# The depthwise convolution of two FFN chunks on four 64x64 tiles of TensorE, with half of their channels swapped

### What does this kernel compute?

```
def bit_linear(x, w):                       # x rounded to 8 bits per row, w rounded to -1, 0, 1
    xq = act_quant(x); wq = weight_quant(w)
    return einsum('bsd,hd->bsh', xq, wq)
h = bit_linear(layernorm(h1), w1)           # 256 -> 1024 channels
h = conv1d(h, conv_w, padding 1, groups=1024) + conv_b   # three taps for each channel
h = silu(h)
out = h1 + bit_linear(h, w2)                # 1024 -> 256
```

### What was edited?

Chunk 6 is convolved by TensorE as well, so its taps on ScalarE, VectorE and GpSimd go. The channels of the last two chunks are laid out on the host so that the upper half of chunk 6 and the lower half of chunk 7 have changed places before SiLU. Each tap is now four f32 matmuls with 64x64 diagonal weights, one for each pair of a row half h and a column half n, into banks 2 and 3. ScalarE copies both chunks and applies SiLU to both from PSUM. Chunk 2's expansion moves behind the one that needed its bank, into the next `feed`.

```diff
-VC = HC - 1
+VC = HC - 2
-SIDE = (2, 3, 4, 5, 6)
+SIDE = (2, 3, 4, 5)
...
-        tap_diag = sb("tap_diag", [P, 3, P], F32)
+        tap_diag = sb("tap_diag", [P, 2, 3, 64], F32)
...
             def convolve(b):
-                pe.wait_ge(s["p_copied"], b + 1)
+                pe.wait_ge(s["p_copied"], 2 * b + 2)
...
-                o = bank[VC % 4]
-                nc.tensor.matmul(o[:, :], tap_diag[:, 1, :], p_copy[:, :], start=True, stop=False)
-                nc.tensor.matmul(o[:, 1:T], tap_diag[:, 0, :], p_copy[:, 0:T - 1], start=False, stop=False)
-                nc.tensor.matmul(o[:, 0:T - 1], tap_diag[:, 2, :], p_copy[:, 1:T],
-                                 start=False, stop=True).then_inc(s["conv_psum"], 1)
+                for k in (1, 0, 2):
+                    o_cols, p_cols = ((1, T), (0, T), (0, T - 1))[k], ((0, T - 1), (0, T), (1, T))[k]
+                    for n in range(2):
+                        for h in range(2):
+                            rows = slice(64 * h, 64 * (h + 1))
+                            mm = nc.tensor.matmul(bank[VC % 4 + h][64 * n:64 * (n + 1), slice(*o_cols)],
+                                                  tap_diag[rows, n, k, :], p_copy[n][rows, slice(*p_cols)],
+                                                  start=(k == 1), stop=(k == 2))
+                mm.then_inc(s["conv_psum"], 1)
...
             def feed(i, par):          # TensorE
-                    for c in range(3, 6):
+                    for c in range(2, 6):
                         expand(i + 2, c)
...
                     expand(i + 3, 1)
-                    expand(i + 3, 2)
...
-            def silu_last(b, r):
+            def silu_last(b, r, n):
...
-                nc.scalar.activation(pair(r, HC // 2 - 1)[:, 1, :], bank[VC % 4][:, :], ACT.Silu,
-                                     bias=cb[:, VC:HC]).then_inc(s["silu_last"], 1)
+                nc.scalar.activation(pair(r, HC // 2 - 1)[:, n, :], bank[VC % 4 + n][:, :], ACT.Silu,
+                                     bias=cb[:, VC + n:VC + n + 1]).then_inc(s["silu_last"], 1)
...
             def feed(i, par):          # ScalarE
-                    silu_last(i + 2, par)
+                    silu_last(i + 2, par, 0)
+                    silu_last(i + 2, par, 1)
                 if live[3]:
                     left_tap(i + 3, 2)
-                if live[2]:
-                    silu(i + 2, par, 3)
...
-                    copy_last(i + 3)
+                    copy_chunk(i + 3, 0)
+                    copy_chunk(i + 3, 1)
                 if live[2]:
                     copy_scale(i + 2)
                 if live[3]:
                     silu(i + 3, 1 - par, 1)
-                    if on_side(i + 3, 6):
-                        left_tap(i + 3, 6)
-                    middle_tap(i + 3, 6)
                     silu(i + 3, 1 - par, 2)
...
             def feed(i, par):          # VectorE
-                if live[2]:
-                    if not on_side(i + 2, 6):
-                        left_outer(i + 2, 6)
-                    right_outer(i + 2, 6)
...
+    def turned(a):                     # on the host, for conv_b and w2
+        last = a[VC * P:].reshape(2, 2, 64, -1).transpose(1, 0, 2, 3).reshape(a[VC * P:].shape)
+        return np.concatenate([a[:VC * P], last])
```

More of the change, by code:

```diff
@@ L26 @@
 SC = H // QH
-VC = HC - 1
+VC = HC - 2
 POOL_PAIR = 0
-SIDE = (2, 3, 4, 5, 6)
+SIDE = (2, 3, 4, 5)
 PLAIN = (0, 1)
-def on_side(b, c):
-    return c in SIDE and (b, c) != (B - 1, VC - 1)
 EMB_SCALE = 0.15
@@ L199, in build @@
         o_copy = [sb("o_copy", [P, TT, D], F32), shared]
-        tap_diag = sb("tap_diag", [P, 3, P], F32)
-        p_copy = k_blk[:, :, :, :].rearrange("p c h l -> p (c h l)")
+        tap_diag = sb("tap_diag", [P, 2, 3, 64], F32)
+        p_copy = [marks[:, :, :].rearrange("p g t -> p (g t)").bitcast(F32), k_blk[:, :, :, :].rearrange("p c h l -> p (c h l)")]
         pre = sb("pre", [P, 4, T], F32)
         side = [wa[:, :, :].rearrange("p c d -> p (c d)")[:, n * T:(n + 1) * T] for n in range(3)]
-        side += [r2[:, :], marks[:, :, :].rearrange("p g t -> p (g t)").bitcast(F32),
-                 counts[:, :, :].rearrange("p g t -> p (g t)").bitcast(F32)]
+        side += [r2[:, :]]
         top = r1[:, :]
@@ L228, in build @@
         tap_right = [sem(f"tap_right_{c}") for c in range(VC)]
-        tap_left = {c: sem(f"tap_left_{c}") for c in PLAIN + (VC - 1,)}
+        tap_left = {c: sem(f"tap_left_{c}") for c in PLAIN}
         side_ready = {c: sem(f"side_ready_{c}") for c in SIDE}
@@ L509, in expand @@
                 n, before = (c - 4, b) if c >= 4 else (c + 4, b - 1)
-                if n == VC:
-                    wait(pe, s["silu_last"], before + 1)
+                if n >= VC:
+                    wait(pe, s["silu_last"], 2 * before + n - VC + 1)
                 else:
@@ L523, in convolve @@
             def convolve(b):
-                pe.wait_ge(s["p_copied"], b + 1)
+                pe.wait_ge(s["p_copied"], 2 * b + 2)
                 if b == 0:
-                    pe.wait_ge(s["conv_ready"], 4)
-                o = bank[VC % 4]
-                nc.tensor.matmul(o[:, :], tap_diag[:, 1, :], p_copy[:, :], start=True, stop=False)
-                nc.tensor.matmul(o[:, 1:T], tap_diag[:, 0, :], p_copy[:, 0:T - 1], start=False, stop=False)
-                nc.tensor.matmul(o[:, 0:T - 1], tap_diag[:, 2, :], p_copy[:, 1:T],
-                                 start=False, stop=True).then_inc(s["conv_psum"], 1)
+                    pe.wait_ge(s["conv_ready"], 3)
+                for k in (1, 0, 2):
[7 more added lines that the diff above has]
+                mm.then_inc(s["conv_psum"], 1)
             def turn_top(b):
@@ L649, in _ @@
             expand(2, 1)
-            expand(2, 2)
             for i in range(B - 2):
@@ L657, in _ @@
             turn_top(B - 1)
-            pe.wait_ge(s["silu_last"], B)
+            pe.wait_ge(s["silu_last"], 2 * B)
             pe.wait_ge(tap_right[4], B)
@@ L830, in middle_tap, with copy_chunk @@
                 act.wait_ge(p_psum[c], b + 1)
-                wait(act, silu_ready[(c // 2 + 2) % 4], b + c // 4)
+                wait(act, silu_ready[(2, 1, 0)[c // 2]], b + c // 4)
                 nc.scalar.activation(pre[:, c % 4, :], bank[c % 4][:, :], ACT.Identity, bias=cb[:, c:c + 1],
                                      scale=cws[:, c, 1:2]).then_inc(tap_mid[c], 1)
-            def copy_last(b):
-                act.wait_ge(p_psum[VC], b + 1)
+            def copy_chunk(b, n):
+                act.wait_ge(p_psum[VC + n], b + 1)
                 wait(act, s["conv_psum"], b)
-                nc.scalar.activation(p_copy[:, :], bank[VC % 4][:, :], ACT.Copy).then_inc(s["p_copied"], 1)
+                nc.scalar.activation(p_copy[n], bank[VC % 4 + n][:, :], ACT.Copy).then_inc(s["p_copied"], 1)
             def silu(b, r, q):
@@ L845, in silu @@
                     act.wait_ge(s["wq_ready"], 2)
-                for c in range(2 * q, min(2 * q + 2, VC)):
+                for c in (2 * q, 2 * q + 1):
                     act.wait_ge(tap_right[c], b + 1)
-                    if on_side(b, c):
+                    if c in SIDE:
                         act.wait_ge(side_added[c], b + 1)
@@ L854, in silu @@
                 k = 2 * (q % 2)
-                n = min(2, VC - 2 * q)
-                nc.scalar.activation(pair(r, q)[:, 0:n, :], pre[:, k:k + n, :], ACT.Silu).then_inc(silu_ready[q], 1)
-            def silu_last(b, r):
+                nc.scalar.activation(pair(r, q)[:, :, :], pre[:, k:k + 2, :], ACT.Silu).then_inc(silu_ready[q], 1)
+            def silu_last(b, r, n):
                 if b < 2:
@@ L945, in _ @@
             middle_tap(0, 5)
-            left_tap(0, 6)
             middle_tap(0, 4)
@@ L951, in _ @@
             silu(0, 0, 1)
-            copy_last(0)
+            copy_chunk(0, 0)
+            copy_chunk(0, 1)
             silu(0, 0, 2)
-            middle_tap(0, 6)
             middle_tap(1, 0)
@@ L961, in _ @@
             layer_norm(B - 2, 1)
-            silu(0, 0, 3)
-            silu_last(0, 0)
+            silu_last(0, 0, 0)
+            silu_last(0, 0, 1)
             layer_norm(B - 2, 2)
@@ L986, in _ @@
             layer_norm(B - 1, 0)
-            left_tap(1, 6)
-            copy_last(1)
+            copy_chunk(1, 0)
+            copy_chunk(1, 1)
             layer_norm(B - 1, 1)
-            middle_tap(1, 6)
             layer_norm(B - 1, 2)
@@ L996, in _ @@
             scale_up(B - 1)
-            silu_last(1, 1)
+            silu_last(1, 1, 0)
+            silu_last(1, 1, 1)
             round_up(B - 1, 0)
-            silu(1, 1, 3)
             round_up(B - 1, 1)
@@ L1011, in _ @@
             middle_tap(2, 5)
-            copy_last(2)
+            copy_chunk(2, 0)
+            copy_chunk(2, 1)
             copy_scale(1)
-            left_tap(2, 6)
             silu(2, 0, 1)
-            middle_tap(2, 6)
             silu(2, 0, 2)
@@ L1020, in _ @@
```

(33 more changed lines are left out.)

### What did one profiled run look like?

How to read it: one execution, slowest core, us unless ns; L and a number is a source line. 1 busy time by engine, 2 the same in 40 slices (tenths; PEclk the granted TensorE clock), 3 DMA queues, 4 the chain that set the end, 5 groups by cost and what they waited for, 6 DMA issues and landing times.

```text
span 253.1 us, 4258 instructions
## 1 busy us (share of the span) xinstructions
PE 234.8 (93%) x1383; PEld 152.7 (60%) x1391; DVE 219.4 (87%) x384; ACT 208.1 (82%) x362; POOL 172.6 (68%) x162
## 2 busy tenths in 40 slices
PE   7988899999999999999999778989899898998984
PEld 4743487777777777478666344555545555464863
DVE  3888889897878787495899899999999999999976
ACT  4665865868687878899999999999999999999720
POOL 5044524588989896797658968768579584877950
PEclk9999999999999999999999999999999999999999
DMA  6900000004040404004012040040202002020144
GB/s 184 383 2 3 1 0 3 1 0 85 0 84 3 84 0 85 0 1 83 3 37 46 3 85 0 0 83 4 83 0 74 13 0 83 3 83 0 36 135 166
DMA packets 22230, 12.26 MB, mean 48 GB/s; under 512 B 17232, under 2 KB 21584, under 8 KB 21952
## 3 DMA queue, kind: packets, MB, share of 16 engines
q1 hardware_dynamic: 22208, 11.99, 17.5%
HBM read 3.60 MB, written 4.19 MB: 31 GB/s over the span
## 4 chain that ended last, share of the span: by engine, by line
PE 38%; DVE 29%; ACT 19%; issue 9%; POOL 2%; DMA 1%; ACTq 0%; DVEq 0%; SPq 0%; another core or an unknown queue 0%
DVE r L1440 11%; PE bank L421 10%; PE bank L518 9%; ACT hid L856 5%; PE bank L398 4%; ACT xn L743 4%; ACT pre L832 4%; PE bank L570 3%; PE bank L541 2%; DVE pre L1420 2%; DVE stats L1300 2%; POOL st L1078 2%; PE bank L419 2%; DVE bank L1268 2%; DVE hid_q L1482 1%
## 5 line engine op out<-in xcount | busy, mean ns | idle before, releaser
L518 PE MATMUL bank<-xs_t,w1t 128*128 128x512 f16 x256 | 60.9, 379 | 1.1 <-ACT hid L864 0.9
L1430 DVE SCALAR_TENSOR_TENSOR pre<-bank,cws,pre 128x511 f32<-128x511 f32 x56 | 39.9, 740 | 4.0 <-ACT pre L832 3.6
L1131 POOL TENSOR_TENSOR pre<-pre,wa 128x511 f32<-128x511 f32 x24 | 30.0, 1273 | 19.5 <-DVE pre L1430 19.5
L832 ACT ACTIVATE pre<-bank,cb,cws 128x512 f32<-128x512 f32 x56 | 42.6, 794 | 0.7
L518 PEld LDWEIGHTS bank<-xs_t,w1t 128*128 128x128 f16 x256 | 24.0, 98 | 30.4 <-issue 4.8
L1071 POOL TENSOR_TENSOR hid<-hid,count 128x1024 f32<-128x1024 f32 x15 | 35.1, 2357 | 7.4 <-ACT hid L721 7.4
L1440 DVE TENSOR_REDUCE r<-hid 128x512 f32<-128x4096 f32 x8 | 35.4, 4419 | 0.3 <-issue 0.3
L398 PEld LDWEIGHTS bank<-v_blk,hid 128*128 128x128 f32 x256 | 31.0, 192 | 4.9 <-DVE y_norm L1288 3.4
L856 ACT ACTIVATE hid<-pre 128x1024 f32<-128x1024 f32 (+1 forms) x32 | 33.7, 1052 | 0.3 <-POOL pre L1131 0.3
L421 PE MATMUL bank<-wp,y_t 128*128 128x256 f32 x128 | 32.0, 380 | 0.0
L398 PE MATMUL bank<-v_blk,hid 128*128 128x68 f32 x256 | 31.4, 274 | 0.5 <-DVE y_norm L1288 0.3
(11 more groups left out here) (165 smaller groups left out, 494.7 us busy)
## 6 DMA issues: line engine op xcount, KB each, us to landing
out<-h SPq DMA_DIRECT2D x7, 512.0 KB, 2.9
hid<-in_w SPq DMA_DIRECT2D x2, 1024.0 KB, 7.7
wa<-in_w_attn SPq DMA_DIRECT2D x1, 768.0 KB, 4.6
wp<-in_w_proj SPq DMA_DIRECT2D x1, 256.0 KB, 8.9
out<-h SPq DMA_DIRECT2D x1, 256.0 KB, 2.1
out<-h SPq DMA_DIRECT2D x2, 128.0 KB, 2.0
shared<-in_emb SPq DMA_DIRECT2D x1, 128.0 KB, 2.1
r<-in_ck SPq DMA_DIRECT2D x2, 64.0 KB, 2.0
```

The lines of the kernel that those rows point to most:

```text
L518: mm = nc.tensor.matmul(bank[c % 4][:, :], w1t[:, j, c * P:(c + 1) * P], xs_t[:, b, a, :, j, :], start=(j == 0 and a == 0), stop=(j == DC ...
L832: nc.scalar.activation(pre[:, c % 4, :], bank[c % 4][:, :], ACT.Identity, bias=cb[:, c:c + 1], scale=cws[:, c, 1:2]).then_inc(tap_mid[c], 1)
L1131: nc.gpsimd.tensor_tensor(pre[:, c % 4, 1:T], pre[:, c % 4, 1:T], side[SIDE.index(c)][:, 1:T], ALU.add).then_inc(side_added[c], 1)
L1430: V.scalar_tensor_tensor(pre[:, c % 4, 0:T - 1], bank[c % 4][:, 1:T], cws[:, c, 2:3], pre[:, c % 4, 0:T - 1], ALU.mult, ALU.add).then_inc( ...
```

### How fast was the old version?

| what | before |
|---|---|
| median time | 254.5 us (254.38 to 254.64) |
| time of the profiled execution | 254.88 us, span 253.1 us |
| TensorE matmul busy | 234.8 us, 93% of the span |
| VectorE busy | 219.4 us, 87% |
| ScalarE busy | 208.1 us, 82% |
| GpSimd busy | 172.6 us, 68% |
| granted TensorE clock | 1.0 of 2.4 GHz |
| chain that ended last | PE 38%, DVE 29%, ACT 19%, issue 9%, POOL 2% |
| left tap on ScalarE (L823, 128x511) | 24 of mean 695 ns |
| left tap added on GpSimd (L1131, 128x511) | 24 of mean 1273 ns |
| copy of chunk 7 (L839, 128x512), 160 to 186 us | 0.60 us |
| SiLU of chunk 7 (L864, 128x512), 160 to 186 us | 0.74 us |

### What happened to the run time?

New time over old: 1.008, so slower.

The changed kernel takes 256.52 us (median of 4 runs, 256.37 to 256.74) against 254.5 us (4 runs, 254.38 to 254.64): a ratio of 1.008, with a 95% interval of 1.0062 to 1.0097. It is 2.0 us slower, where 269 us was forecast. The profiled execution took 256.41 us, with a span of 254.6 us.

A forecast was written before the change was run, and what follows sets the result against it. The prediction took TensorE, lengthened by the convolution, as the bound: 254.5 us plus 13 for six steady sequences and 4 for the two before, less about 2 for taps leaving the tail, gives 269 us, range 250 to 277 us.

The forecast's parts named there:

- Period and prices: Steady part: one sequence takes 15.15 us; VectorE loses a right tap of 0.74 us, ScalarE a middle tap of 0.79 us.
- The convolution's cost: Convolution on TensorE: 24 instructions, only neighbouring tiles overlapping, about 13 slots of 0.43 us, 5.6 us in place of 2.6.
- The sum around it: TensorE in the steady part: 14.3 + 3.0 = 17.3 us for a sequence, 2.2 us above the present period.
- TensorE's 14.3 us: TensorE's share of each sequence before the longer convolution is added; nearly unchanged if the four tiles run together.
- The best case: Four tiles run together, VectorE's 0.74 us comes off most periods, kernel 250.5 us; chance of faster by over 0.2%: 0.30.
- the 14.4 us for a sequence: Steady part: shortest period the removed taps could give, 14.4 us at best, if TensorE's share stayed as it is.

### Why was the prediction wrong?

The measured outcome was 2.0 us slower (256.5 against 254.5 us), and the forecast was 269 us. That the side was right is luck: the cost that the forecast was built on is not there, and the one that is there it did not have.

**Main cause.** The convolution of two chunks needs a second PSUM bank, and it took bank 2, which the expansion of the next sequence's chunk 2 used right behind chunk 1. That expansion had to move behind contract, ScalarE waits 0.59 us for it at its left tap in every sequence, and a loop closes: middle and right tap of chunk 4, chunk 0, convolution, chunk 1, contract, chunk 2, left tap, and then ScalarE's work without a gap up to the next middle tap of chunk 4. It takes 15.34 us for a sequence, where 15.12 were taken before. Two edits that each aim at this loop agree: with the convolution in bank 4 and the expansion back in its place the kernel took 255.11 us, and with only two neighbours of ScalarE's order swapped, to fill the wait, 255.05 us, both with 15.10 us for a sequence. Delaying the convolution instead, by putting the copy of the scales ahead of the copies of the chunks, made it 15.73 us and 259.2 us. The prediction has no term for this wait, though the change itself moves the expansion.

**Period and prices: right.** The prediction read 15.15 us for a sequence, 0.74 us for a right tap and 0.79 us for a middle tap; 15.12 was measured over four sequences, and exactly these instructions went.

**The convolution's cost: the step that failed.** The prediction took a slot of 0.43 us (the spacing of two f32 instructions), 24 instructions, and assumed that the two instructions of one f32 matmul, being on the same tile and next to each other, let only neighbouring tiles overlap: 13 slots, 5.6 us, TensorE at 17.3 us for a sequence. The trace has six slots of four instructions each, 2.74 us. All four tiles run their first instruction together, and then all four their second, as the starts are read. The Trainium skill, in "TensorEngine Tiling (Array Packing)", section Key Properties, says that tiles work independently and that different tiles can load weights and multiply in parallel; this trace agrees, with four starts within 0.03 us. The same section says that a change of tiling mode drains TensorE; the trace is in keeping with that, with a first slot of 0.48 us and 0.55 us from the last slot's start to the next instruction, 0.17 us more in all than the six slots took before. No run changed the tiling mode alone.

**The sum around it: too low.** The prediction added the longer convolution to TensorE's 14.3 us, as if it would first fill the 0.8 us in which TensorE is idle. With plain 128x128 matmuls the convolution took 5.20 us instead of 2.57; that sum gives 14.3 + 2.6 = 16.9 us for a sequence, and 17.71 were measured, with 276.34 us for the kernel (one run). The 2.63 us came on top of the old 15.12 nearly in full, and TensorE was still idle for 0.7 us in each sequence (busy for 68.11 of 70.85 us over four).

**The best case: wrong too.** If the tiles ran together, the prediction said, TensorE would stay near 14.3 us and VectorE's 0.74 us would come off most periods, for 250.5 us. They did run together, and nothing came off. It took the smallest slack of three engines for the bound, but the engines are tied by semaphores into loops, and loops that chunk 6 wasn't in lie close beneath the old period. With the new loop cut, 15.10 us remained. Halving GpSimd's adds as well (which leaves part of the left taps out) gave 15.04, and expanding chunk 1 ahead of the convolution on top of that 14.91; the same reorder with whole adds stayed at 15.12. So the most that these edits gave, with GpSimd relieved for free, was 0.2 us for a sequence. That kernel took 254.21 us, and the kernel before took 254.19 us when its adds were halved too. By the profile TensorE is busy for 58.66 us over four sequences in the changed kernel and in the one at 14.91, that is 14.7 us for each (57.45 us, 14.4 for each, before), so the 14.4 us for a sequence that the prediction held possible were out of reach even without a wait. In the kernel before, halved adds took only 0.04 us off a sequence; VectorE is busy there for 29.48 and ScalarE for 29.25 of 30 us, which was read and not tested.

**The balance.** Of the 2.0 us, 1.4 are the new loop, by the two runs that cut it. They still stand 0.5 to 0.6 us above the kernel before. The trace of the changed kernel has 0.6 us more in the stretch behind the last find_top: TensorE waits 1.15 us for the copy of chunk 7 there (0.25 before), so the last convolution starts at 233.69 instead of 231.96 (the kernel after, then the kernel before):

```profile
233.69 0.65 PE L526 MATMUL bank<-marks,tap_diag 64*64 64x512 f32 x2 [1.15 <-ACT k_blk L834]
```

```profile
231.96 1.13 PE L529 MATMUL bank<-k_blk,tap_diag 128*128 128x512 f32 x2 [0.25 <-ACT k_blk L839]
```

Behind the 64 matmuls of contract that follow, TensorE takes up find_top's result 0.77 us after find_top's end (243.42 against 242.65) instead of 0.06 us. In the kernel with two neighbours of ScalarE's order swapped this stretch is 253.0 - 237.0 = 16.0 us, against 15.8, and in the one at 14.91 us for a sequence 252.3 - 235.8 = 16.5: there it takes back most of what the shorter sequences gave. The rest of the 0.5 to 0.6 us stays open, and the traces can hardly place it, as the profiled execution before was 0.4 us above its median. Open too is what holds the last of these kernels at 14.91 us; TensorE's own work and VectorE's wait of 0.71 us for the scales weren't separated.

### What carries over to other kernels?

Free time on the busiest engines is not yet a shorter period: list the loops that close from one iteration to the next, with their lengths, and ask which of them contain the work that is taken away. When work moves to TensorE, price the PSUM bank as well as the matmuls: whoever used that bank next moves too, and the engine that reads it may wait for it in every iteration. Here swapping two neighbours of the waiting engine's order filled the wait and brought back 1.4 of 2.0 us. And when an engine is idle for 5% of a loop, don't count that time as room for more work before you know which waits it lies in.

### What did the runs show of the hardware?

Four f32 matmuls on 64x64 tiles, 512 columns each, took the place of one on 128x128: a slot was 0.43 us either way, with 24 instructions in 2.74 us against six in 2.57. The two instructions of each f32 matmul did not hold up the other tiles: four start within 0.03 us, read as all four tiles' first ones, and 0.48 us later the next four, their second ones. The six slots took 0.17 us more than before, 0.05 in the first and 0.12 behind the last. Ahead of them lies about another 0.1 us, an estimate from the kernel with chunk 1 ahead of the convolution: its last two matmuls of 0.21 us start at 187.09, the copies had ended at 186.57, and the convolution starts at 187.62; before the change the same spacing left no gap (171.66 and 172.09). The weight loads for a 64x64 f32 tile took 0.13 us (0.19 us for 128x128), and eight of them ran within the first slot. The granted clock was 1.0 of 2.4 GHz with either form.
